# LSTM with module choice: rows as module, step and sequence, gates of 128 columns, eight steps in a group

## What was changed

A row is now (module, one of eight steps, sequence), without halves; a gate takes 128 columns in a bank of its own. f shares its bank with the logits, the banks of f, i and g are doubled, the bank of o is single and is prepared for the next group at the end of the last step of a group. x parts are computed for eight steps at once, in four stages. A turn is one matmul over 128 columns, c is spread by one matmul, with sel holding the pick for all four modules, and the choice is a maximum on VectorE. The tanhs are one for each gate.

```diff
-HF = C // 2
-IG, LOGITS, LF = slice(0, 2 * HF), slice(2 * HF, 2 * HF + S), slice(2 * HF, 3 * HF + S)
-F, O, FO = slice(2 * HF + S, 3 * HF + S), slice(3 * HF + S, 4 * HF + S), slice(2 * HF + S, 4 * HF + S)
-GATES = 4 * HF + S
+F, LOGITS, FL = slice(0, C), slice(C, C + S), slice(0, C + S)
+I, G, O = (slice(S + n * C, S + (n + 1) * C) for n in (1, 2, 3))
+GATES = 4 * C + S
 
 LEAD = 2.0 ** 64
 
 
 
-GROUP = 4
-ROW = 2 * B
+GROUP = 8
+ROW = B
 WIN = GROUP * ROW
-BROWS = 64 + 2 * S
+BROWS = 64 + S
...
-            tig, tf, to = sb("tig", [C, 2 * HF], on=p), sb("tf", [C, HF], on=p), sb("to", [C, HF], on=p)
+            tf, ti, tg, to = (sb(n, [C, C], on=p) for n in ("tf", "ti", "tg", "to"))
             tc = sb("tc", [C, B], on=p)
-            uu, vv, c2 = sb("uu", [C, HF], on=p), sb("vv", [C, HF], on=p), sb("c2", [C, HF], on=p)
-            over, behind = sb("over", [C, S], on=p), sb("behind", [C, 1], on=p)
-
-            g_ig, g_lf, g_o = ([ps(f"{n}{i}", on=p) for i in range(2)] for n in ("g_ig", "g_lf", "g_o"))
-            cr, fill = ps("cr", on=p), ps("fill", on=p)
+            uu, vv, c2 = sb("uu", [C, C], on=p), sb("vv", [C, C], on=p), sb("c2", [C, C], on=p)
+            behind = sb("behind", [C, 1], on=p)
+
+            g_fl, g_i, g_g = ([ps(f"{n}{i}", on=p) for i in range(2)] for n in ("g_fl", "g_i", "g_g"))
+            g_o, cr = ps("g_o", on=p), ps("cr", on=p)
             s_pl = sem("place_ready")
-            s_ig, s_m, s_f, s_o = sem("ig_ready"), sem("modules_behind"), sem("logits_f_ready"), sem("o_ready")
-            s_tig, s_tf, s_to, s_cc = sem("ig_tanh"), sem("f_tanh"), sem("o_tanh"), sem("c_copied")
-            s_sel = sem("sel_ready")
+            s_f, s_i, s_g, s_o = (sem(n + "_ready") for n in ("f_logits", "i", "g", "o"))
+            s_tf, s_ti, s_tg, s_to, s_cc = sem("f_tanh"), sem("i_tanh"), sem("g_tanh"), sem("o_tanh"), sem("c_copied")
+            s_m, s_sel = sem("modules_behind"), sem("sel_ready")
...
             def chosen_c(t):
-                at = HF + S + B * (t % GROUP)
-                return g_lf[t // GROUP % 2][:, at:at + B]
+                at = C + S + B * (t % GROUP)
+                return g_fl[t // GROUP % 2][:, at:at + B]
 
             def chosen_o(t):
-                return g_o[t // GROUP % 2][:, HF + B * (t % GROUP):HF + B * (t % GROUP + 1)]
+                return g_i[t // GROUP % 2][:, C + B * (t % GROUP):C + B * (t % GROUP + 1)]
...
-                def x_part(bank, cols, k, half):
-                    at = WIN * k + 1 - half
+                def x_part(bank, cols, k):
                     for s in range(S):
-                        nc.tensor.matmul(bank[32 * s:32 * s + WIN, 0:cols.stop - cols.start], xz[:, at:at + WIN], wx[:, s, half, cols],
+                        nc.tensor.matmul(bank[32 * s:32 * s + WIN, 0:cols.stop - cols.start], xs[:, WIN * k:WIN * (k + 1)], wx[:, s, cols],
                                          start=False, stop=False, skip_group_check=True)
 
 
                 def prepare(k, stage):
-                    ig, lf, o = g_ig[k % 2], g_lf[k % 2], g_o[k % 2]
                     if stage == 0:
-                        bias_part(ig, IG)
-                        bias_part(lf, LF)
-                        bias_part(o, O)
-                        x_part(ig, IG, k, 0)
+                        bias_part(g_fl[k % 2], FL)
+                        bias_part(g_i[k % 2], I)
+                        bias_part(g_g[k % 2], G)
                     if stage == 1:
-                        x_part(ig, IG, k, 1)
-                        x_part(lf, LF, k, 0)
+                        x_part(g_fl[k % 2], FL, k)
                     if stage == 2:
-                        x_part(lf, LF, k, 1)
-                        x_part(o, O, k, 0)
+                        x_part(g_i[k % 2], I, k)
                     if stage == 3:
-                        x_part(o, O, k, 1)
+                        x_part(g_g[k % 2], G, k)
+
+                def prepare_o(k):
+                    bias_part(g_o, O)
+                    x_part(g_o, O, k)
 
 
                 def state_part(bank, t, cols):
-                    n, m = cols.stop - cols.start, ROW * (t % GROUP + 1)
-                    for half in range(2):
-                        at = WIN * (t // GROUP) + 1 - half
-                        for s in range(S):
-                            last = nc.tensor.matmul(bank[32 * s:32 * s + m, 0:n], hs[:, at:at + m], wh[:, s, half, cols],
-                                                    start=False, stop=True, skip_group_check=True)
+                    at, m = WIN * (t // GROUP), ROW * (t % GROUP + 1)
+                    for s in range(S):
+                        last = nc.tensor.matmul(bank[32 * s:32 * s + m, 0:cols.stop - cols.start], hs[:, at:at + m], wh[:, s, cols],
+                                                start=False, stop=True, skip_group_check=True)
                     return last
 
                 def c_logits(t):
                     at, m = WIN * (t // GROUP), ROW * (t % GROUP + 1)
                     for s in range(S):
-                        nc.tensor.matmul(g_lf[t // GROUP % 2][32 * s:32 * s + m, 0:S], cs[:, at:at + m], wc[:, s, :],
+                        nc.tensor.matmul(g_fl[t // GROUP % 2][32 * s:32 * s + m, LOGITS], cs[:, at:at + m], wc[:, s, :],
                                          start=False, stop=False, skip_group_check=True)
 
 
                 def turn(bank, stat, which):
-                    for half in range(2):
-                        last = nc.tensor.matmul(bank[HF * half:HF * (half + 1), :], stat[:, :], which[:, half:ROW:2],
-                                                start=False, stop=True, skip_group_check=True)
-                    return last
+                    return nc.tensor.matmul(bank, stat[:, :], which, start=False, stop=True, skip_group_check=True)
...
                 for t in range(T):
                     k, tt = divmod(t, GROUP)
-                    ig, lf, o = g_ig[k % 2], g_lf[k % 2], g_o[k % 2]
                     if t:
 
                         pe.wait_ge(s_cc, t)
                         c_logits(t)
 
                         pe.wait_ge(s_h, t)
-                        state_part(lf, t, LF).then_inc(s_f, 1)
-                        state_part(ig, t, IG).then_inc(s_ig, 1)
-                        state_part(o, t, O).then_inc(s_o, 1)
+                        state_part(g_fl[k % 2], t, FL).then_inc(s_f, 1)
+                        state_part(g_i[k % 2], t, I).then_inc(s_i, 1)
+                        state_part(g_g[k % 2], t, G).then_inc(s_g, 1)
+                        state_part(g_o, t, O).then_inc(s_o, 1)
                     else:
-                        nc.tensor.matmul(cr[:, 0:HF], hs[:, 0:C], hs[:, 0:HF], start=True, stop=True).then_inc(s_ig, 1)
+                        nc.tensor.matmul(cr[:, 0:C], hs[:, 0:C], hs[:, 0:C], start=True, stop=True).then_inc(s_i, 1)
                     if k + 1 < GROUPS:
                         prepare(k + 1, tt)
-                    if FILL:
-                        keep_clock(FILL)
 
                     nxt = (tt + 1) % GROUP
-                    which = sel[tt][:, ROW * nxt:ROW * (nxt + 1)] if t else const(K_SEL0)[:, ROW:2 * ROW]
-                    spread = sel[tt][:, 0:ROW * (nxt + 1)] if t else const(K_SEL0)
+                    picked = sel[tt] if t else const(K_SEL0)
+                    which = picked[:, ROW * nxt:ROW * (nxt + 1)]
 
                     if t:
                         pe.wait_ge(s_sel, t)
@@ -959,57 +954,61 @@
                         if t:
 
                             pe.wait_ge(s_c2, t)
-                        for s in range(S):
-                            last = nc.tensor.matmul(cr[32 * s:32 * s + ROW * (nxt + 1), 0:HF], spread, (c2 if t else uu)[:, :], start=True, stop=True)
-                        last.then_inc(s_crep, 1)
+                        nc.tensor.matmul(cr[:, 0:C], picked[:, :], (c2 if t else uu)[:, :], start=True, stop=True).then_inc(s_crep, 1)
+                    if tt == GROUP - 1 and k + 1 < GROUPS:
+                        prepare_o(k + 1)
...
-                    k = t // GROUP
-                    ig, lf, o = g_ig[k % 2], g_lf[k % 2], g_o[k % 2]
+                    p2 = t // GROUP % 2
 
                     if t:
                         act.wait_ge(s_f, t)
-                        nc.scalar.activation(over[:, :], lf[:, 0:S], ACT.Relu, accum_out=behind[:, :]).then_inc(s_m, 1)
-                        nc.scalar.activation(tf[:, :], lf[:, S:S + HF], ACT.Tanh).then_inc(s_tf, 1)
-
-                    act.wait_ge(s_ig, t + 1)
-                    nc.scalar.activation(tig[:, :], ig[:, 0:2 * HF], ACT.Tanh).then_inc(s_tig, 1)
+                        nc.scalar.activation(tf[:, :], g_fl[p2][:, F], ACT.Tanh).then_inc(s_tf, 1)
+
+                    act.wait_ge(s_i, t + 1)
+                    nc.scalar.activation(ti[:, :], g_i[p2][:, 0:C], ACT.Tanh).then_inc(s_ti, 1)
+
+                    if t:
+                        act.wait_ge(s_g, t)
```

(135 more changed lines are left out.)

1 line of the change is left out of this document (added).

## What the kernel has to compute

```python
def step(carry, x_t):
    h, c = carry
    sel_in = jnp.concatenate([h, c, x_t], axis=-1)
    logits = sel_in @ W_sel.T + b_sel
    onehot = jax.nn.one_hot(jnp.argmax(logits, axis=-1), Sx, dtype=x_t.dtype)
    g_all = jnp.einsum('bi,sgi->bsg', x_t, W_ih) + jnp.einsum('bh,sgh->bsg', h, W_hh) + b_ih + b_hh
    g = jnp.einsum('bsg,bs->bg', g_all, onehot)
    h2, c2 = _lstm_activate(g, c)
    return ((h2, c2), h2)

def _lstm_activate(gates, c):
    i, f, g, o = jnp.split(gates, 4, axis=-1)
    c_new = jax.nn.sigmoid(f) * c + jax.nn.sigmoid(i) * jnp.tanh(g)
    h_new = jax.nn.sigmoid(o) * jnp.tanh(c_new)
    return (h_new, c_new)
```

## Baseline

| what | us |
|---|---|
| time, median of 3 runs | 1643.34 |
| the profiled execution's own time | 1660.61 |
| its span (slowest core) | 1658.8 |
| spans of the 8 cores | 1617.3 to 1658.8 |
| PE busy | 1500.9 (90%), 46164 matmul records |
| PE weight loads busy | 1151.0 (69%) |
| ScalarE busy | 690.0 (42%) |
| VectorE busy | 635.4 (38%) |

### Profiler output for the unedited kernel

How to read it: one execution, slowest core, us unless ns; L and a number is a source line. 1 busy time by engine, 2 the same in 40 slices (tenths; PEclk the granted TensorE clock), 3 DMA queues, 4 the chain that set the end, 5 groups by cost and what they waited for, 6 DMA issues and landing times.

```text
span 1658.8 us, 100650 instructions; the slowest of 8 cores (1617.3 to 1658.8 us)
## 1 busy us (share of the span) xinstructions
PE 1500.9 (90%) x46164; PEld 1151.0 (69%) x46164; DVE 635.4 (38%) x2783; ACT 690.0 (42%) x3750; POOL 66.7 (4%) x172
## 2 busy tenths in 40 slices
PE   8963999989999999999999999999899999999998
PEld 3341666667777777777777777777777777777777
DVE  1253457523333333333333333333333333333333
ACT  2242447734444444444444444444344444444444
POOL 2031111100000000000000000000000000000000
PEclk9965559979999999999999999999999999999999
DMA  9106133000000000000000000000000000000000
GB/s 229 42 29 169 25 51 51 2 2 5 6 5 6 5 6 5 6 5 6 5 6 5 6 5 6 5 6 5 6 5 6 5 6 5 6 5 6 5 6 6
DMA packets 15779, 31.90 MB, mean 19 GB/s; under 512 B 2444, under 2 KB 10780, under 8 KB 15100
## 3 DMA queue, kind: packets, MB, share of 16 engines
q1 hardware_dynamic: 15356, 25.46, 7.1%
HBM read 19.36 MB, written 6.09 MB: 15 GB/s over the span
## 4 chain that ended last, share of the span: by engine, by line
issue 73%; PE 5%; POOL 1%; DVE 0%; ACT 0%; POOLq 0%; DVEq 0%
PE g_ig L898 1%; PE g_lf L911 1%; PE g_lf L898 1%; POOL ob L854 1%; PE g_o L898 0%; PE cr L963 0%; PE g_lf L905 0%; PE fill L861 0%; PE g_ig L872 0%; PE g_o L911 0%; PE g_lf L872 0%; PE g_o L872 0%; PE g_ig L865 0%; PE cr L920 0%; ACT tig L979 0%
## 5 line engine op out<-in xcount | busy, mean ns | idle before, releaser
L898 PE MATMUL g_ig<-wh,hs 128*16 128x128 f32 (+3 forms) x7920 | 332.7, 274 | 17.7 <-issue 17.0
L1002 DVE TENSOR_SCALAR sel<-kc,behind 128x8 f32<-128x8 f32 x495 | 114.6, 231 | 451.4 <-ACT over L975 451.4
L898 PE MATMUL g_o<-wh,hs 128*16 128x64 f32 (+3 forms) x7920 | 230.7, 220 | 25.1 <-issue 24.6
L975 ACT ACTIVATE over<-g_lf 128x4 f32<-128x4 f32 x495 | 85.8, 173 | 370.9 <-PE g_lf L898 370.9
L898 PE MATMUL g_lf<-wh,hs 128*16 128x68 f32 (+3 forms) x7920 | 228.2, 227 | 8.2 <-issue 7.4
L898 PEld LDWEIGHTS g_ig<-wh,hs 128*16 128x16 f32 (+3 forms) x7920 | 206.6, 100 | 32.6 <-issue 32.2
L898 PEld LDWEIGHTS g_o<-wh,hs 128*16 128x16 f32 (+3 forms) x7920 | 186.0, 100 | 35.1 <-issue 34.8
L986 ACT ACTIVATE tc<-g_lf 128x4 f32<-128x4 f32 x496 | 86.4, 174 | 293.8 <-PE g_lf L911 293.6
L1020 DVE SCALAR_TENSOR_TENSOR hs<-g_o,tc 128x4 f32<-128x4 f32 x496 | 80.6, 163 | 267.6 <-ACT tc L986 258.1
L979 ACT ACTIVATE tig<-g_ig 128x128 f32<-128x128 f32 x496 | 138.1, 278 | 73.4 <-PE g_ig L898 39.6
L963 PE MATMUL cr<-c,sel 128*24 128x64 f32 (+3 forms) x3952 | 158.5, 226 | 5.2 <-issue 5.2
(11 more groups left out here) (138 smaller groups left out, 2082.9 us busy)
## 6 DMA issues: line engine op xcount, KB each, us to landing
X<-x_dram SPq DMA_DIRECT2D x31, 250.0 KB, 10.7
q_stack<-q_scratch SPq DMA_DIRECT2D x24, 124.0 KB
k_stack<-k_scratch SPq DMA_DIRECT2D x24, 124.0 KB
v_scratch<-vt SPq DMA_DIRECT2D x4, 496.0 KB
vx<-v_scratch SPq DMA_DIRECT2D x4, 496.0 KB
q_scratch<-parts SPq DMA_DIRECT2D x4, 372.0 KB
k_scratch<-parts SPq DMA_DIRECT2D x4, 372.0 KB
wx<-w_ih_dram SPq DMA_DIRECT2D x1, 1040.0 KB
```

The costliest lines, as they stand in the source:

```text
L898: last = nc.tensor.matmul(bank[32 * s:32 * s + m, 0:n], hs[:, at:at + m], wh[:, s, half, cols], start=False, stop=True, skip_group_check=True)
L975: nc.scalar.activation(over[:, :], lf[:, 0:S], ACT.Relu, accum_out=behind[:, :]).then_inc(s_m, 1)
L1002: nc.vector.tensor_scalar(sel[tt][:, ROW * nxt:ROW * (nxt + 1)], const(K_PICK)[:, ROW * tt:ROW * (tt + 1)], behind[:, 0:1], 0.5, ALU.is_gt ...
```

## Timing with the edit

Change in run time: +22.3%.

The changed kernel took 2012.3 us, median of four runs (2005.05 to 2019.11), against 1648.61 us for the kernel before in the same number of runs: a ratio of 1.2233, 95% interval 1.215 to 1.2316. It is slower by 22%. The ratio leaves out the runs in which the cores of one die were slowed down, so it is not quite the quotient of the two medians.

A forecast was written before the change was run, and what follows sets the result against it. The prediction took each step as a chain through all engines. Added terms of 0.31 us less 0.18 gave +0.13 at worst, +0.05 likely; 496 steps make 25 us, so 1667 us, range 1605 to 1715.

The forecast's parts named there:

- the 25 us that it adds: Whole loop: 496 steps, each likely 0.05 us longer, make 25 us.
- A loop from 403 us on, 2.53 us a step: Loop of 496 steps: 2.53 us each, 2.29 undisturbed, 0.24 from stops in PE's issue or x parts delaying the turn.
- Fewer instructions give 0.18 us a step back: TensorE in each step: instructions fall from about 178 to 105, gaining 0.15 to 0.2 us, 0.18 in the sum.
- uu ends 0.05 to 0.1 us later as VectorE takes over the maximum: VectorE in each step: maximum, vv, choice and uu in a row, on wider tiles; 0.07 us in the sum.
- A turn of 128 columns is 0.1 us longer: Turns on TensorE: a load of 128 columns takes 195 ns against 135, so about 0.1 us later.
- The copy of c holds back its logits by 0.1 us: Spreading of c: one matmul of 128 columns behind wider loads, the logits of c wait for it; 0.1 us.
- The single o bank costs 0.3 us once in eight steps: Between two groups: the single o bank is prepared, 0.3 us in eight steps, 0.04 us a step.
- The faster side: issue gaps vanish and the copy is swallowed, -0.03 to -0.10 us a step, 1595 us: Each step: TensorE's slack swallows the copy, gaps vanish, -0.03 us; vv hidden too, -0.10; chance 0.22 faster by over 2%.
- The small credit for the gaps: TensorE's issue gaps and delayed turns: of 0.24 us a step only 0.18 was counted as gained.

## Review

### Why the prediction was wrong

The forecast was 1667 us, within 1605 to 1715, from a chain of durations read in a kernel whose loop ran at a granted clock of 1.00. (Its base of 1643 us and the 25 us that it adds make 1668.) The time was 2012.3 us. What failed is a step that the prediction took without a word: that the clock of the kernel before would be the clock of the new one.

The main cause is TensorE's clock. In the LSTM it was 1.00 before and 0.71 after (mean of three windows from 500 to 1400 us). At 1.00 a step of the changed kernel takes 2.49 to 2.52 us, or 2.78 after the preparation of the o bank; at 0.50 it takes 3.8 to 4.7 us. With two matmuls of zeros added to each of the four steps that have no x parts, the clock was 1.00 again and the kernel took 1604.22 us: more work, 408 us less. From the first h to the end of the span the loop took 1658.8 - 357.1 = 1301.7 us before, 2011.5 - 375.9 = 1635.6 after, and 1602.4 - 344.8 = 1257.6 with the zeros. So the change gains 44 us in the loop at a full clock, and the clock costs 378. The first h in the three, in this order:

```profile
357.09 0.16 DVE L1020 SCALAR_TENSOR_TENSOR hs<-g_o,tc 128x4 f32<-128x4 f32 x1 [0.59 <-ACT tc L986]
...
375.90 0.16 DVE L1019 SCALAR_TENSOR_TENSOR hs<-g_i,tc 128x4 f32<-128x4 f32 x1 [0.70 <-PE g_i L909]
...
344.76 0.16 DVE L1022 SCALAR_TENSOR_TENSOR hs<-g_i,tc 128x4 f32<-128x4 f32 x1 [0.70 <-PE g_i L909]
```

The diff also takes out `keep_clock(FILL)`, which would put matmuls of zeros into each step. That is not the cause: `FILL` was 0, and the trace of the kernel before has 16 such matmuls ahead of the loop, from 348.0 to 354.0 us, as the changed kernel has too, and none in it.

Two parts of the change together brought the clock down, and undoing either one was enough. With the same x parts laid in halves into six steps of eight instead of three it was 0.99 and the kernel took 1638.19 us. With each turn back as two matmuls of 64 columns, the x parts left where the change puts them, it was 0.98 to 1.00 and the kernel took 1568.47 us. The single copy of c adds a share: with four copies alone the clock was 0.82 and the time 1826.27 us. With both the turns of 64 columns and the four copies the clock was 0.99 to 1.00 and the time 1552.98 us. The steps without x parts alone are not enough: the kernel before kept 0.97 to 1.00 when every second group of four steps lost its x parts, and took 1599.75 us.

Point by point, at a clock of 1.00, with the kernel of the added zeros for the changed one:

- *A loop from 403 us on, 2.53 us a step.* Wrong: the first h is written at 357.1 us, so a step was 1301.7 / 495 = 2.63 us. An undisturbed step, which only its own chain holds up, took 2.29 us, so the part above it was 0.34 us and not 0.24.
- *Fewer instructions give 0.18 us a step back.* Too small. An undisturbed step of the changed kernel is 2.49 to 2.52, one of each eight is 2.78, and the mean of a group 2.536. So all but about 0.01 of the 0.34 above the undisturbed step is gone, apart from the o bank's share. That the number of instructions did it is not shown: no run changed it alone, and with half of the x parts left out the kernel before had a mean step of (1598.0 - 360.5) / 495 = 2.50 us, 0.21 above the undisturbed one.
- *uu ends 0.05 to 0.1 us later as VectorE takes over the maximum.* It ends 1.51 us after the first state matmul instead of 1.49: 0.02. VectorE's operation itself grows from 0.23 to 0.29 us, but it starts at 1.22 us instead of 1.26, as g has a tanh of its own that ends at 1.19; vv is done by then, at 1.14, and the choice at 1.29 does not hold uu back.
- *A turn of 128 columns is 0.1 us longer.* It was: from the start of uu's load to the tanh of c 0.42 us instead of 0.33. The load itself has a mean of 188 ns with the zeros added, against 135 for 64 columns; the forecast had 195, from a group ahead of the loop. The Trainium skill, "TensorE: Matmul & The Clock Gate", section "LDWEIGHTS (loading the stationary operand)", lets a load grow with its columns alone, at columns / 1.2 ns; its 53 ns for 64 more columns, an estimate from that page, is what the two rows differ by.
- *The copy of c holds back its logits by 0.1 us.* By 0.07 at the start of the state's part: 0.28 us after h starts instead of 0.21.
- *The single o bank costs 0.3 us once in eight steps.* It does: 2.78 against 2.49 to 2.52.
- *The faster side: issue gaps vanish and the copy is swallowed, -0.03 to -0.10 us a step, 1595 us.* At a full clock this is what comes out: 2.536 instead of 2.63, -0.09 us, and 1604.22 us. The prediction gave a chance of 0.22 to a kernel faster by over 2%.

The small credit for the gaps, with the wrong start of the loop behind it, pulled the forecast up: it added 25 us in the loop, where the kernel at a full clock takes 44 less, a miss of 69 us. The clock is worth 378.

What stays open is what it is in a wide turn, and in the single copy, that takes the clock away. The wide turns load 128 columns to stream 4, and their two loads take 0.30 us where the four loads of 64 columns take 0.20. But both parts also make the step longer for the same gate columns. Four kernels have their x parts in the same three steps of eight; in the steps without x parts, at a clock of 1.00, they line up by the length of a step: 2.50 to 2.52 us in the changed kernel (clock 0.71), 2.45 with the four copies (0.82), 2.38 to 2.40 with turns of 64 columns (0.98 to 1.00), 2.34 to 2.35 with both (0.99 to 1.00). The kernel before, with half of its x parts left out, has such steps of 2.3 us and fits in (0.97 to 1.00). So the same work in a longer step would explain these kernels as well as the kind of matmul does, and no run separates the two.

Two simpler readings fail. The time for which TensorE waits ahead of the turns in such a step is 0.28 us both in the changed kernel and with turns of 64 columns. The count of matmuls alone is not it either: splitting the three turns and splitting the copy each adds 6 records a step, and one gave 0.98 to 1.00, the other 0.82. Spreading the x parts in halves adds 3 records a step, fewer than the four copies do, so its 0.99 is not explained by their number, though x parts spread without halving were not tried. Nor were the wide turns put alone into the kernel before, so how much of the loss they would make there was not tried.

### What to carry to other kernels

Before durations of TensorE are carried over to a new version, ask in which stretch it will do less than it does now, and price the chain at both clock levels: here each step costs 2.5 us at 1.00 and 3.8 to 4.7 at 0.50. Side work that fits into a wait, such as parts prepared for later steps, can also keep the clock; here it did when it was spread over six steps of eight rather than finished in three. A loss of this kind is found in the profile by its clock line first, and tested by adding idle matmuls: if the kernel gets faster by doing more, as here by 408 us, it was the clock. And a layout is not judged by one version of it: with the turns of 64 columns and the four copies put back, the new layout took 1552.98 us where the kernel before took 1655.91 in the same session, one run each, 6% less.

### What the runs showed of the hardware

- The busy share of PE in the profile does not tell which clock will be granted. It was 92% in the kernel before (275.97 of 300 us) at 1.00, 94% with spread x parts at 0.99, and 97% in the changed kernel at 0.69: the low clock itself stretches the matmuls (eight state matmuls 0.64 us instead of 0.41) and fills the share. With the added zeros it was 99% at 1.00.
- The edge is narrow. One kernel went from 0.71 to 0.99 with not one column added, only moved and split in halves. In the changed kernel the clock swings in a pattern tied to the groups of eight steps: 23 falls between 400 and 1200 us. The Trainium skill tells of a swing between the same two levels in "TensorE: Matmul & The Clock Gate", section "HAM oscillation — how this bites in real kernels", there with waits for a DMA; here the matmuls wait for VectorE and ScalarE, for 0.28 us ahead of the turns in the step in which the clock fell, and DMA is busy for 1% of the time.
- Matmuls of zeros in bf16 are enough to hold the clock at 1.00: two of them, 256 columns each, in each of four steps of eight. They lie in the wait for the turns, and the steps stayed at the 2.49 to 2.52 us that the changed kernel has at 1.00.
